# Expert stage: the token table of the routed tiles made by TensorE from one-hot operands, in place of indirect writes to DRAM and a reload

## The edit

The 32 indirect writes, the zeroing of the table in DRAM, its reload and the transpose are gone. VectorE now divides each slot number into tile and lane, and writes two float16 operands for each of 32 columns of pairs: the lane as one-hot over 128, and the tile as one-hot over 39 times the token number (into the buffers of `xn`, once these are stored and turned). 32 accumulating matmuls sum them to the table in one bank. This stands in steps 8 to 12 of the shared part. GpSimd now mixes 4 chunks ahead of the gathers and 4 beside them, in place of 3 and 5. One constant (`lane_no`, 128x128) is loaded more, and the loads of the second to fourth batch of x share one semaphore, on which the statistics wait for all three.

```diff
@@ -732,7 +732,7 @@
-def moe_block(nc, w, x1, x1s, xn_rows, expert_out, token_table, routes, scales, w_mix):
+def moe_block(nc, w, x1, x1s, xn_rows, expert_out, routes, scales, w_mix):
@@ -786,6 +786,9 @@
         xn = sb("xn", [P, 2, LT, D])
+        lane_hot = xn[:, 0].rearrange("p t d -> p (t d)").bitcast(F16).rearrange("p (k q) -> p k q", q=P)
+        reached = xn[:, 1].rearrange("p t d -> p (t d)")[:, 0:2 * TT * RT].rearrange("p (k r) -> p k r", r=RT)
+        tile_hot = xn[:, 1].rearrange("p t d -> p (t d)").bitcast(F16)[:, 4 * TT * RT:6 * TT * RT].rearrange("p (k r) -> p k r", r=RT)
         pick = xn[0:GR, 1].rearrange("p t d -> p (t d)")[:, 0:GR * P]
@@ -818,8 +821,9 @@
         owner_u = sb("owner_u", [P, RT], U32)
-        no_token = sb("no_token", [RT, P])
-        table = sb("table", [RT, P])
+        lane_no = sb("lane_no", [P, P])
+        high = sb("high", [P, 2 * TT])
+        low = sb("low", [P, 2 * TT])
         table_u = sb("table_u", [P, RT], U32)
@@ -832,14 +836,13 @@
         consts = sem("consts")
-        x_in = [sem(f"x_in{b}") for b in range(B)]
+        x_in = [sem("x_in_first"), sem("x_in_rest")]
         raw_in = [sem("raw_in_even"), sem("raw_in_odd")]
         split_hi = sem("split_hi")
         split_lo = sem("split_lo")
         small_hi = sem("small_hi")
         small_lo = sem("small_lo")
         filled_in = sem("filled_in")
-        zeroed = sem("zeroed")
         tanh_done = sem("tanh_done")
@@ -857,8 +860,7 @@
         routes_out = sem("routes_out")
-        scattered = sem("scattered")
-        table_in = sem("table_in")
+        hot_done = sem("hot_done")
         up_done = sem("up_done")
@@ -881,7 +883,7 @@
         mix_out = sem("mix_out")
-        CONSTS = 12
+        CONSTS = 13
         block = stack.enter_context(nc.Block())
@@ -931,16 +933,14 @@
                              (lower, "lower"), (expert_no, "expert_no"), (thresholds, "thresholds"), (tile_no, "tile_no"),
-                             (token_no, "token_no")):
+                             (token_no, "token_no"), (lane_no, "lane_no")):
                 sp.dma_start(dst if src == "pick" else dst[:], w[src]).then_inc(consts, 16)
             sp.dma_start(gates[:, 0:1], w["g_ffn"][0:1].partition_broadcast(P)).then_inc(consts, 16)
             sp.dma_start(gates[:, 1:2], w["g_ffn"][1:2].partition_broadcast(P)).then_inc(consts, 16)
             raw(0)
             raw(1)
             for b in range(1, B):
-                sp.dma_start(xs[:, b], x1[b].rearrange("(t p) d -> p t d", p=P)).then_inc(x_in[b], 16)
-            sp.wait_ge(filled_in, 4)
-            sp.dma_start(token_table.rearrange("(t p) o -> t (p o)", p=P), no_token[:]).then_inc(zeroed, 16)
+                sp.dma_start(xs[:, b], x1[b].rearrange("(t p) d -> p t d", p=P)).then_inc(x_in[1], 16)
             send_xn(0)
@@ -958,8 +958,6 @@
             sp.dma_start(scales, scaled[:]).then_inc(routes_out, 16)
-            sp.wait_ge(scattered, 16 * 2 * TT)
-            sp.dma_start(table[:], token_table.rearrange("(t p) o -> t (p o)", p=P)).then_inc(table_in, 16)
             send_x1s(B - 1)
@@ -1008,15 +1006,14 @@
             nc.gpsimd.memset(ones16[:], 1.0).then_inc(filled_in, 1)
-            nc.gpsimd.memset(no_token[:], 0.0).then_inc(filled_in, 1)
-            pool.wait_ge(filled_in, 4)
+            pool.wait_ge(filled_in, 3)
             nc.gpsimd.memset(restart[:, :, 0], 0.0).then_inc(filled_in, 1)
             load_mix(0)
             pool.wait_ge(var_done, 1)
             nc.gpsimd.tensor_tensor(rstd[:, 0:LT], var_eps[:, 0:LT], half[:, 0:LT], ALU.pow).then_inc(rstd_done, 1)
             pool.wait_ge(var_done, 2)
             nc.gpsimd.tensor_tensor(rstd[:, LT:2 * LT], var_eps[:, LT:2 * LT], half[:, LT:2 * LT], ALU.pow).then_inc(rstd_done, 1)
-            BEFORE = 3
+            BEFORE = 4
             BESIDE = (RT - 2) // (GROUPS - BEFORE)
@@ -1026,13 +1023,6 @@
                     nc.gpsimd.tensor_tensor(rstd[:, 2 * LT:TT], var_eps[:, 2 * LT:TT], half[:, 2 * LT:TT], ALU.pow).then_inc(rstd_done, 1)
-            pool.wait_ge(where_done, 1)
-            pool.wait_ge(zeroed, 16)
-            for k in (0, 1):
-                for t in range(TT):
-                    pool.indirect_dma_start(token_table, bass.IndirectOffsetOnAxis(where_u[:, k, t:t + 1], 0),
-                                            token_no[:, t:t + 1], None).then_inc(scattered, 16)
-
@@ -1150,7 +1140,7 @@
             def stats_of(b):
-                dve.wait_ge(x_in[b], 16)
+                dve.wait_ge(x_in[min(b, 1)], 16 * (B - 1) if b else 16)
                 for i in range(LT):
@@ -1199,7 +1189,7 @@
                 nc.vector.tensor_copy(member16[:], member[:]).then_inc(member_done, 1)
-                dve.wait_ge(filled_in, 5)
+                dve.wait_ge(filled_in, 4)
                 link(nc.vector.tensor_tensor_scan(upto[:].rearrange("p e t -> p (e t)"), restart[:].rearrange("p e t -> p (e t)"),
@@ -1225,6 +1215,38 @@
+
+            def reach():
+
+                dve.wait_ge(xn_sent[0], 16 * (B // 2))
+                dve.wait_ge(xn_sent[1], 16 * (B // 2))
+                dve.wait_ge(xT_done, DT * B)
+                slots = where[:].rearrange("p k t -> p (k t)")
+                link(nc.vector.tensor_scalar_mul(low[:], slots, 1.0 / P))
+                link(nc.vector.tensor_tensor(reached[:], over(low[:], 2, [P, 2 * TT, RT]), over(tile_no[:], 1, [P, 2 * TT, RT]), ALU.is_ge))
+                link(nc.vector.reduce_sum(high[:], reached[:], AX_X))
+                link(nc.vector.scalar_tensor_tensor(low[:], high[:], float(-P), slots, ALU.mult, ALU.add))
+                link(nc.vector.tensor_scalar_add(low[:], low[:], float(P)))
+
+            def tile_of():
+
+                link(nc.vector.tensor_tensor(reached[:, :, 0:RT - 1], reached[:, :, 0:RT - 1], reached[:, :, 1:RT], ALU.subtract))
+                for k in (0, 1):
+                    rows = slice(TT * k, TT * (k + 1))
+                    nc.vector.tensor_tensor(tile_hot[:, rows], reached[:, rows], over(token_no[:], 2, [P, TT, RT]), ALU.mult)\
+                        .then_inc(hot_done, 1)
+
+            def lane_of(k):
+
+                rows = slice(TT * k, TT * (k + 1))
+                nc.vector.tensor_tensor(lane_hot[:, rows], over(lane_no[:], 1, [P, TT, P]), over(low[:, rows], 2, [P, TT, P]), ALU.is_equal)\
+                    .then_inc(hot_done, 1)
+
+            def table_of():
+                dve.wait_ge(rank_done, 2)
+                nc.vector.tensor_copy(table_u[:], prep[TABLE_USE % 2][:, 0:RT]).then_inc(prep_read, 1)
+                dve.wait_ge(prep_read, TABLE_USE + 1)
+                dve.sem_inc(tables_done, 1)
@@ -1281,10 +1303,15 @@
                     split(SPLIT_AT[g])
-            dve.wait_ge(rank_done, 2)
-            nc.vector.tensor_copy(table_u[:], prep[TABLE_USE % 2][:, 0:RT]).then_inc(prep_read, 1)
-            dve.wait_ge(prep_read, TABLE_USE + 1)
-            dve.sem_inc(tables_done, 1)
+                if g == RANK_AFTER + 2:
+                    reach()
+                if g == RANK_AFTER + 3:
+                    tile_of()
+                if g == RANK_AFTER + 4:
+                    lane_of(0)
+                    lane_of(1)
+                if g == RANK_AFTER + 6:
+                    table_of()
             x1s_of(B - 1)
@@ -1349,12 +1376,20 @@
                 pe.wait_ge(small_hi, 4)
-                pe.wait_ge(filled_in, 5)
+                pe.wait_ge(filled_in, 4)
                 dst = bank(RANK_USE)
                 flat = "p e t -> p (e t)"
                 nc.tensor.matmul(dst[:, 0:NE * TT], lower16[:], member16[:].rearrange(flat), start=True, stop=False)
                 nc.tensor.matmul(dst[:, 0:NE * TT], ones16[:], upto16[:].rearrange(flat), start=False, stop=True)
                 nc.tensor.matmul(dst[:, NE * TT:NE * TT + NE], ones16[:], upto16[:, :, TT - 1], start=True, stop=True).then_inc(rank_done, 1)
+
+            def token_table():
+
+                pe.wait_ge(hot_done, 4)
+                dst = bank(TABLE_USE)
+                for k in range(2 * TT):
+                    mm = nc.tensor.matmul(dst[:, 0:RT], lane_hot[:, k, :], tile_hot[:, k, :], start=(k == 0), stop=(k == 2 * TT - 1))
+                mm.then_inc(rank_done, 1)
@@ -1404,8 +1439,8 @@
                     ranks()
-            pe.wait_ge(table_in, 16)
-            nc.tensor.transpose(bank(TABLE_USE)[:, 0:RT], table[:], ident[0:RT, 0:RT]).then_inc(rank_done, 1)
+                if g == RANK_AFTER + 5:
+                    token_table()
@@ -2086,6 +2119,7 @@
         "tile_no": np.tile(np.arange(RT, dtype=np.float32), (P, 1)),
+        "lane_no": np.tile(np.arange(P, dtype=np.float32), (P, 1)),
         "token_no": np.arange(B * L, dtype=np.float32).reshape(TT, P).T,
@@ -2103,13 +2137,12 @@
     expert_out = nc.dram_tensor("expert_out_scratch", [RT, P, D], F32, kind="Internal").ap()
-    token_table = nc.dram_tensor("token_table_scratch", [RT * P, 1], F32, kind="Internal").ap()
```

(2 more changed lines are left out.)

## The computation

```python
x = x + tanh(g_xattn[0]) * ssm(ctx_1024, layernorm(x))
x = x + tanh(g_ffn[0]) * moe(layernorm(x))            # the stage changed
x = x + tanh(g_xattn[1]) * attention(layernorm(x), ctx_1024)
x = x + tanh(g_ffn[1]) * ffn(layernorm(x))            # hidden passes a Hadamard transform

def moe(x):
    xf = x.reshape(-1, D)                              # 2048 tokens
    top_logits, top_idx = top_k(xf @ gate_w, 2)
    top_gates = softmax(top_logits)
    gates = sum(one_hot(top_idx, 8) * top_gates[..., None], axis=1)
    h = gelu(einsum('nd,edh->neh', xf, w1) + b1)
    out_e = einsum('neh,ehd->ned', h, w2) + b2
    routed = einsum('ne,ned->nd', gates, out_e)
    return routed + gelu(xf @ shared_w1 + shared_b1) @ shared_w2 + shared_b2
```

## Baseline

| | |
|---|---|
| median of 3 runs | 1529.78 us (1529.7 to 1535.23) |
| profiled execution, its own time | 1528.09 us |
| its span | 1526.3 us |
| mean granted TensorE clock | 0.862 |
| busy: PE, DVE, POOL, ACT | 1248.9, 986.2, 606.0, 565.4 us |
| GpSimd's weight mixing (64 operations) | 82.2 us |
| GpSimd's 39 row gathers, issue only | 38.5 us |
| expert stage, from its first load to its last operation | 557.7 to 860.0 us |
| scatters of token numbers | 649.1 to 698.0 us |
| bias rows of the experts (2 MB): issued; time to landing | 700.9 us; 8.8 us |
| second routed tile: its up products start | 720.8 us |

### One profiled run, no edit

How to read it: one execution, slowest core, us unless ns; L and a number is a source line. 1 busy time by engine, 2 the same in 40 slices (tenths; PEclk the granted TensorE clock), 3 DMA queues, 4 the chain that set the end, 5 groups by cost and what they waited for, 6 DMA issues and landing times. The chain is left out here.

```text
span 1526.3 us, 18442 instructions
## 1 busy us (share of the span) xinstructions
PE 1248.9 (82%) x6338; PEld 695.4 (46%) x6339; DVE 986.2 (65%) x1348; ACT 565.4 (37%) x913; POOL 606.0 (40%) x403
## 2 busy tenths in 40 slices
PE   7876877877555627986998567999999999999998
PEld 3444444544444523433776333454445444544443
DVE  7898999999999968653656365755353335333222
ACT  5557746756744523442444143431131003100000
POOL 0766976985996605585787202000200020000000
PEclk8885985797555558997999878999999999999999
DMA  6001103102000047476666525121400040000000
GB/s 242 1 23 47 56 15 111 56 1 111 21 35 28 1 131 250 130 151 169 185 189 192 180 83 169 60 65 42 124 1 0 1 124 0 1 1 28 1 0 28
DMA packets 47991, 116.51 MB, mean 76 GB/s; under 512 B 7998, under 2 KB 9228, under 8 KB 46640
## 3 DMA queue, kind: packets, MB, share of 16 engines
q1 hardware_dynamic: 38912, 88.55, 17.6%
q0 software_dynamic: 9008, 27.02, 6.4%
HBM read 84.16 MB, written 31.40 MB: 76 GB/s over the span
## 5 line engine op out<-in xcount | busy, mean ns | idle before, releaser
L278 POOL TENSOR_TENSOR s_drive<-s_du,s_b_all 128x1024 f32<-128x1024 f32 x128 | 303.2, 2383 | 143.1 <-DVE s_state L533 105.3
L533 DVE TENSOR_TENSOR_SCAN s_state<-scan_decay,s_drive 128x1024 f32<-128x1024 f32 x128 | 291.7, 2279 | 2.8 <-POOL s_drive L278 2.8
L657 PE MATMUL scan_turned<-s_ident,s_state 128*128 128x128 f32 x1024 | 206.8, 362 | 101.5 <-DVE s_acc L545 99.8
L657 PEld LDWEIGHTS scan_turned<-s_ident,s_state 128*128 128x128 f32 x1024 | 163.7, 188 | 172.2 <-DVE s_state L533 130.2
L407 ACT ACTIVATE scan_decay<-s_delta,s_a_neg 128x511 f32<-128x511 f32 x256 | 165.9, 682 | 174.5 <-DVE s_state L533 174.3
L1872 DVE SCALAR_TENSOR_TENSOR f_hid<-ffn_u,f_sg 128x512 f32<-128x512 f32 x64 | 44.2, 691 | 227.8 <-PE ffn_u L1997 227.8
L1997 PE MATMUL ffn_g<-f_xt,f_wg 128*128 128x512 f16 x768 | 180.3, 385 | 13.2 <-DVE f_hid L1872 11.8
L545 DVE SCALAR_TENSOR_TENSOR s_acc<-scan_turned,s_c_col,s_acc 128x512 f32<-128x512 f32 x256 | 178.6, 736 | 17.6 <-PE scan_turned L657 15.5
L2006 PE MATMUL ffn_out<-f_wo,f_h 128*128 128x512 f16 x768 | 175.6, 379 | 1.4 <-DVE f_wo L1802 1.4
L1997 PE MATMUL ffn_u<-f_xt,f_wl 128*128 128x512 f16 x768 | 176.7, 380 | 0.0
L1686 POOL TENSOR_TENSOR f_rstd<-f_var_eps,f_half 128x4 f32<-128x4 f32 x8 | 8.2, 1025 | 395.9 <-DVE f_var_eps L1825 395.9
(11 more groups left out here) (219 smaller groups left out, 1628.6 us busy)
## 6 DMA issues: line engine op xcount, KB each, us to landing
expert_out_scratch<-m_xs SPq DMA_DIRECT2D x39, 256.0 KB, 2.0
s_b_all<-b_rows_scratch SPq DMA_DIRECT2D x4, 2048.0 KB, 7.2
s_b_all<-b_rows_scratch SPq DMA_DIRECT2D x4, 1536.0 KB, 8.0
m_raw_up<-w_up SPq DMA_DIRECT2D x10, 512.0 KB, 6.6
m_raw_dn<-w_down SPq DMA_DIRECT2D x10, 512.0 KB, 7.6
s_xs<-x SPq DMA_DIRECT2D x4, 1024.0 KB, 5.7
x_scratch<-s_xs SPq DMA_DIRECT2D x4, 1024.0 KB, 4.3
m_xs<-x_scratch SPq DMA_DIRECT2D x4, 1024.0 KB, 11.5
```

The source lines that it names most:

```text
L278: nc.gpsimd.tensor_tensor(drive[:, k % RING], du[:, b % 2, 2 * j:2 * j + 2, :], b_all[:, n, :].unsqueeze(1).broadcast_to([P, 2, L]), ALU.m ...
L533: nc.vector.tensor_tensor_scan(dst, by, add, 0.0, ALU.mult, ALU.add).then_inc(scan_done, 1)
L657: mm = nc.tensor.transpose(dst[:, e * P:(e + 1) * P], src(e), ident[:])
```

## Timing with the edit

Change in run time: -0.9%.

The changed kernel took 1520.05 us (1513.28 to 1523.97) where the kernel before took 1532.32 us on the same chip: a ratio of 0.991, 95% interval 0.9882 to 0.9938. Timed once more, beside the experiments, it took 1523.89 us against 1530.62: 0.9958, interval 0.9938 to 0.9977. The profiled executions differ by 7.7 us of span (1526.3 to 1518.6 us), and that difference can be followed.

A forecast was written before the change was run, and what follows sets the result against it. TensorE was taken to bound the kernel where the change acts. Terms of 13 us gained and 6.5 lost, leaned slightly further for the clock, gave about 8 us, so 1521.8 us, likely between 1514 and 1528.

The forecast's parts named there:

- The gap between the shared and the routed part closes, 10 us: Handover from shared expert to routed tiles: second routed tile starts near 710.7 instead of 720.8, 10 us off the path.
- The scatters stop crowding the weight loads, 1 us: Weight loads: 32 scatters of tiny packets no longer crowd them, 1 us gained.
- The additional mixing chunk beside a stretch in which VectorE is full, 1.5 us: Stage ahead of the routed one: the extra mixing chunk on GpSimd beside VectorE's full stretch, 1.5 us lost.
- One chunk fewer beside the routed tiles, 2 us gained: Routed stage: one mixing chunk leaves it for the earlier stage, 2 us gained.
- VectorE's one-hot work 2.5 us: Shared part: about 12 us more VectorE work mostly fits in its slack, but one shared step waits, 2.5 us lost.
- the matmuls 1: Shared part: TensorE's 32 small matmuls for the table cost about 1 us.
- the shared semaphore 1.5: Second batch's statistics: they wait for all three remaining loads and one more constant, 1.5 us straight to the path.
- Less waiting lets the clock rise sooner, the last 1.5 us of the 8: TensorE's clock: less waiting lets it rise sooner, the reason to lean slightly beyond the sum, to about 8 us.
- The strongest way to a slower time: Shared part: one-hot work, slowed by GpSimd's mixing, holds up three steps by 4 us each, 1533 us; chance of slower 0.07.

## Review

### Why the prediction was right, and where its sum was not

**The main cause.** The kernel got faster because the 32 indirect writes of single numbers are gone, not first of all because the table comes earlier. Left out of the kernel before, with the late reload kept, their absence brings the first routed up product 13.2 us closer to the stage's first load (146.9 us for 160.0). Put back beside the on-chip table, with the same 3 mixing chunks ahead, they push it out by 12.6 us (158.9 for 146.3), and the kernel goes from 1515.5 to 1531.02 us. While they run in the kernel before, the 512 KB weight loads land after 6.9 to 7.8 us in place of 4.2 to 5.2 us and the 1 MB stores after 14.5 in place of 7.8; ScalarE's split of the weights waits for the loads (11.4 us in all), VectorE for ScalarE, TensorE for VectorE, and the granted TensorE clock of that phase is 0.90 in place of 1.00.

The four profiles with 3 mixing chunks ahead make a table of their own. Time from the stage's first load to the first routed up product, in us:

| | table reloaded from DRAM | table made on the chip |
|---|---|---|
| with the scatters | 160.0 | 158.9 |
| without them | 146.9 | 146.3 |

Read down, the scatters cost 13.2 and 12.6 us. Read across, making the table on the chip gains only 1.1 and 0.6 us: it shortens the stretch between the parts (14.3 to 3.8 us with the scatters, 9.7 to 3.8 without), and the shared part in front gets longer by nearly as much (145.8 to 155.1, 137.2 to 142.5). So to this point the on-chip table is worth little by itself; its worth is that it needs no scatters. (Without the scatters the reloaded table is empty: that run leaves out the routing of tokens and shows a price only.)

**The whole, to the first routed up product**, along a chain of profiles from the kernel before to the changed one: 13.2 us gained by the scatters' absence; 5.9 us gained by the early table (9.7 us between the parts without scatters, 3.8 with the table early; some 0.7 of the 9.7 is the slower gather of one row); 5.4 us lost in the shared part by the on-chip table with its additional constant and the shared semaphore (it ends at 142.5 us in place of 137.2); 6.1 us lost to the fourth mixing chunk ahead of the gathers (148.6 for 142.5). The two terms in the middle are two parts of one difference. Sum: 13.2 + 5.9 - 5.4 - 6.1 = 7.6 us (160.0 to 152.4). Each term is the difference of neighbours in the chain, so that the sum closes is no further evidence; each rests on one profile a side, and the two profiles of the changed kernel differ by 0.6 us here.

**The forecast of 8 us, 1521.8 us, held** (1520.05 us, 12.3 less than the kernel before beside it, and 1523.89 in the second timing, 6.7 less), but that it came so near is in good part luck: one term was far too small, and most of the others were too good by about as much together.

- *The gap between the shared and the routed part closes, 10 us.* It did shrink by 10.5 us, and it is as short (3.8 us) with the scatters put back. But 4.6 of them (14.3 to 9.7) the scatters' absence alone would have given. In the kernel before, SyncE issues the bias rows and the reload behind a wait for the third batch's store, and that store lands 15.2 us after its issue (685.71 to 700.9 us); without scatters the bias rows are issued at 690.6 us, 7.8 us behind it, and the reload is there 1.1 us after the shared part's end.
- *The scatters stop crowding the weight loads, 1 us.* This is the term that was mis-sized most: right in its mechanism, and 13 us in size. The kernel before had shown it: ScalarE's waits for the weight loads, and TensorE's 4.0 us wait up to 682.6 us behind them, with a granted clock of 0.54 in the 7.5 us that followed. I took the scatters for cheap because they move next to nothing.
- *The additional mixing chunk beside a stretch in which VectorE is full, 1.5 us.* It cost 6.1 us to the shared part's end and 7 to 8.4 us in the kernel's time. Beside it VectorE's slot computation up to `where_u` took 6.2 us in place of 3.0 (648.00 to 654.20, against 647.47 to 650.44), and TensorE waited 7.1 us in place of 1.4 and then ran at the lower clock: in the changed kernel the clock is 0.66 from 655 to 670 us.
- *One chunk fewer beside the routed tiles, 2 us gained.* It was 0.4 to 0.8 us.
- *VectorE's one-hot work 2.5 us, the matmuls 1, the shared semaphore 1.5.* Together 5, measured 5.4, but not in these parts. With 3 chunks ahead TensorE is already 1.7 us late when it comes to the bias products that open the third batch (98.4 us from the first load, against 96.7 without scatters and with the reload), and that is before any one-hot work: the semaphore and the constant. The next products ran at a lower clock there and lost 1.7 us more; the matmuls took 0.97 us, and TensorE's waits for the half products behind VectorE's one-hot work were 1.1 us in all. VectorE's additional work was 11 us, as the estimate of 12 had it; the two operations of 128x2048 elements took 4.49 us, where 2.73 us for 2048 made 5.5. With the semaphores separate again the first shared step came 1.7 us sooner, and with the fourth chunk ahead the shared part ended at the same time all the same; whether it would with 3 chunks was not run.
- *Less waiting lets the clock rise sooner, the last 1.5 us of the 8.* It didn't show: the mean granted clock of the whole is 0.861, and was 0.862. Around the handover it rose (700 to 715 us: 0.89 in place of 0.73), from 655 to 670 us it fell (0.66 in place of 0.89).

The strongest way to a slower time, one-hot work on VectorE holding up TensorE by three times 4 us, did not happen: with 3 chunks ahead TensorE waits 1.4 us once for the banks that VectorE's sums empty and 1.1 us in all for the half products in that phase. It was GpSimd's mixing that held VectorE up, and it did so in the slot computation ahead of the one-hot work.

What slows the other packets is not isolated. The traces show that the large transfers' packets take 4.7 us of the 16 engines for each MB beside the scatters and 2.9 without, and with the table made on the chip 5.4 and 3.0. The Trainium skill, "DMA: Bandwidth & Descriptors", section "Queues, rings and completion order", says that each DMA engine takes turns between its queues, a packet at a time. The two queues do have packets in the same stretch of the trace, 975 and 2555 in 49 us. But it is my reading, not a measurement, that by turns alone a queue that holds 2.1% of the time would not stretch the others by 60%, and no run here tells whether the indirect writes' descriptors, their targets in DRAM, or their completions do it.

### What to carry to other kernels

Price a scatter of single elements by what the transfers beside it lose, not by its own packets or bytes: compare the landing times of the same loads in a phase with and without it, and follow who waits for those loads. Before moving GpSimd's elementwise work, look what VectorE does at that time: a chunk that had cost under 1 us beside the routed tiles cost 6 to 8 us beside a chain of small dependent VectorE operations at whose end TensorE waits. And run a change's parts singly even when the sum comes out: here the same change with the mixing split 3 and 5 as before took 1515.5 us, where with 4 and 4 it took 1523.89 on the same chip, and making the table on the chip, which closed the gap by 5.9 and 10.5 us, gained about 1 us each time, as the shared part in front grew by 5.4 and 9.4.

### What the runs showed of the hardware that was not expected

- 32 indirect writes of 128 single float32 numbers each, 40 us of GpSimd's issue, lengthened 512 KB loads from 4.2 and 5.2 us to 6.9 and 7.8 us, and in the run with the one-hot work beside them to 8.7 and 10.5 us, with 2.1% and 1.7% of the DMA engines' time in their own packets.
- Beside GpSimd's mixing two of VectorE's operations on two operands in SBUF took 0.97 and 1.25 us in place of 0.29 and 0.29 (128x128 float32), while a reduction with one operand took 0.29 in both, and the operation that reads PSUM and SBUF 2.71 against 2.72. The Trainium skill, "SBUF — State Buffer", section "SBUF: two separate sides", says that a VectorE operation with two SBUF inputs and a GpSimd operation that reads SBUF exclude each other for a whole instruction. The rows named agree with that rule; others do not show it. Two operations with two SBUF inputs were no slower beside the mixing (`m_passed` 0.47 us and 0.48 without, `m_base` 0.17 in both), and two casts of one input were (`m_where_u` 0.45 in place of 0.18, `m_owner_u` 0.62 in place of 0.18). No run here tells why.
- TensorE's granted clock, by the rows below of the changed kernel, fell further behind a wait than in it: from 655 to 662 us it had nothing to do (0.81), and from 662 to 670 us, busy 7.95 of 8 us, it was granted 0.53, about the lower of its two levels (1.2 of 2.4 GHz), so that 12 products took 4.72 us in place of 2.75.

```profile
655.00:662.00 7.00, 0.00 (x0) 0.00 (x0) 6.83 (x13) 3.21 (x4) 5.89 (x5) 0.81 0.14 32
662.00:670.00 8.00, 7.95 (x20) 2.67 (x21) 7.83 (x10) 0.00 (x0) 0.00 (x0) 0.53 0.89 227
```
